# One block for a mixture-of-experts stage, and staged gather indices with spread padding in a graph attention stage

## The chip, the cores and the metric

The kernel runs on one core of a Trainium2 chip. The metric is the device time of one execution in microseconds (us). Engines are named as in the profile: PE is TensorE (PEld its weight loads), DVE VectorE, ACT ScalarE, POOL GpSimd, SP the engine that issues most plain DMAs.

## The reference, cut to what matters

Two graph layers follow each other, each with a residual and a layer norm. The first is a relational attention over 120,000 edges sorted by destination, 3750 nodes, 8 relations and 4 heads. The second is a graph convolution with a residual product, a top-2 mixture of 64 experts and a batch norm.

```python
feat_all = einsum('ni,rhid->rnhd', x, conv_weights)
el = sum(feat_all[typ, src] * attn_l[typ], -1)
er = sum(feat_all[typ, dst] * attn_r[typ], -1)
e = leaky_relu(el + er, 0.2)
alpha = softmax of e over the edges of each dst
h = segment_sum(alpha[..., None] * feat_all[typ, src], dst) + h_bias
x = layernorm(x + h)

h = x * rsqrt(deg_out)
m = segment_sum(h[src], dst) * rsqrt(deg_in)
z = m @ W_gc + b_gc + x @ W_res + b_res
vals, idx = top_k(z @ Wg + bg, 2);  gates = softmax(vals)
# each token goes to its two experts, at most 1024 tokens per expert
y = z + sum over its two experts of gate * (gelu(t @ w1[e] + b1[e]) @ w2[e] + b2[e])
x = layernorm(x + batchnorm(y) * gamma + beta)
```

## The kernel before, in words

Every stage is a block of its own: five programs, one for each engine, that meet only in semaphores. At a block's end its semaphores are cleared and a barrier holds all engines. The stages are setup, table, attention, norm, conv, gate, expert and output.

**Setup** reads source, destination and relation of the edges in blocks of 128 and fills what lies behind the last edge with padding: source 4095 (cut to 3749 for the table), a destination that belongs to no tile, and relation 0. It lists (block, tile of 128 destinations) pairs. The list has room for 1056 pairs in 44 chunks of 24; 1012 are used with these inputs (worked out from the destinations), and the 44 pairs behind them point at a block that is all padding. For each pair the 128 row numbers 8 * source + relation stand in a column of `fidx`.

**Table** writes the feature table: for each node and relation a row of 256 features and 4 source scores (1040 bytes).

**Attention** (`attention_phase`) runs over the 44 chunks. For each chunk GpSimd copies 24 columns of `fidx` into `gidx` (L668), waits for that copy, and then issues 24 indirect gathers of 128 table rows each (L675) into one of two buffers `gat`. Ahead of every eighth gather it waits for `mm_done`, so that the sums of the chunk before last have left the buffer. SP waits for all 24 gathers and tells VectorE (`gathered`), which forms the scores (L807). A chain over VectorE, TensorE and ScalarE follows: scores turned, maxima by scans, exponentials (ScalarE, L732 and L733), features scaled by them (VectorE L836, ScalarE L708), and sums by one-hot matmuls (TensorE, L992). Within that chain VectorE's order puts the scores of the next chunk behind the scaling of this one. TensorE runs a few idle matmuls (L984) in the gaps.

**Gate** (`gate_phase`) handles the 30 tiles of 128 tokens: logits, top two experts, rank of each token in its expert. GpSimd scatters the token numbers into a list with one slot per expert and rank (60 indirect writes, L1610), a list that the norm stage has filled with zeros, so that an empty slot names token 0. SP stores x2 tile by tile (L1587) and, when all 60 writes have landed, loads the list (L1590). VectorE also works out how many further tiles experts with more than 128 tokens need.

**Expert** (`expert_phase`) runs groups of four tiles, 16 groups for the 64 experts and then as many further groups as the routing needs (6 here, 88 tiles in all). SP loads w1 and w2 of a tile (512 KB each) into one of four buffers once the result that last used it is done (`y_ready`). GpSimd copies the index column (L1906) and gathers the tile's tokens (L1909), TensorE turns them (L2010), VectorE copies them out of PSUM (L1976), TensorE multiplies by w1 (L2023), ScalarE applies gelu (L1927), TensorE multiplies by w2 (L2032), VectorE copies the result (L1984) and ScalarE's queue stores it (L1934). Ahead of its first group VectorE works out the gate matrix and each token's output slots (L1957 to L1970), which only the output stage reads.

**Output** gathers each token's two result rows (GpSimd, L2118), adds them and the bias, and does both norms and the store.

## Time and profile before

| what | us |
|---|---|
| runs shown | 3177.89, 3161.96, 3162.26 (median 3162.26) |
| the profiled execution | 3177.2, span 3175.5 |
| busy in it: PE, PEld, DVE, ACT, POOL | 2547.0, 2069.5, 1970.1, 1401.3, 1391.8 |
| stages of it: setup and table | 0 to 346 |
| attention | 346 to 1842 |
| norm and conv | 1842 to 2503 |
| gate | 2503 to 2637 |
| expert | 2637 to 3014 |
| output | 3014 to 3175.5 |

The profiled execution took 3177.2 us, 1.7 us more than its span. Busy shares are means over stages that have different limits: VectorE's 1970.1 us and GpSimd's 1391.8 lie in different places, and what a change in one stage is worth is read from that stage's own rows.

### The profile page before, as it was taken

To read this page: it belongs to the slowest core of one execution; us is meant where nothing else is said; L and a number is where in the kernel's file an instruction comes from. 1 tells how busy PE (TensorE), PEld (TensorE's weight loads), DVE (VectorE), ACT (ScalarE), POOL (GpSimd) and SP (SyncE) were. 2 spreads that over 40 slices of the span, in tenths; PEclk is the share of its full clock that TensorE was granted. 3 is DMA by queue.
4 is the path that set the end of the run, shared out by engine and by line. 5 is a ranking of instruction groups with operands and counts; after the bars stand their busy time and mean duration, and the time that the engine had idled before them with its cause. 6 is when DMAs were issued, how large, how long until landed. Compare 5 with 4: busy or idle time off the path is not lost. (4 is left out here: it accounts for less than half of the span.)

```text
span 3175.5 us, 60698 instructions
## 1 busy us (share of the span) xinstructions
PE 2547.0 (80%) x18773; PEld 2069.5 (65%) x18774; DVE 1970.1 (62%) x4043; ACT 1401.3 (44%) x3279; POOL 1391.8 (44%) x1453
## 2 busy tenths in 40 slices
PE   1999577878788787797879524999999975999883
PEld 1455366666667676676767424999999745888732
DVE  6767566666666666666666458888888463222147
ACT  0333243444434344343434228999999421222202
POOL 1000477777777777777777460000000064222160
PEclk9999688888888888887887766999999987999955
DMA  6343333333333333333334810000000016999731
GB/s 195 122 159 154 115 98 97 97 99 99 99 99 98 97 98 96 96 97 96 101 97 93 65 48 1 0 0 0 0 0 0 14 40 209 329 331 330 261 97 52
DMA packets 166709, 331.63 MB, mean 104 GB/s; under 512 B 27962, under 2 KB 110151, under 8 KB 162567
## 3 DMA queue, kind: packets, MB, share of 16 engines
q0 software_dynamic: 61488, 165.33, 20.6%
q1 hardware_dynamic: 84582, 146.34, 13.4%
q10 hardware_dynamic: 20592, 19.41, 1.8%
q8 instruction: 21, 0.34, 0.0%
q14 instruction: 26, 0.20, 0.0%
HBM read 268.42 MB, written 62.56 MB: 104 GB/s over the span
## 5 line engine op out<-in xcount | busy, mean ns | idle before, releaser
L675 POOL DMA_INDIRECT gat<-feature_table,gidx x1056 | 1094.2, 1036 | 344.0 <-issue 297.4
L992 PE MATMUL pacc<-gat,hot 128*128 128x261 f32 x2112 | 599.1, 442 | 1.8 <-DVE gat L836 1.8
L992 PEld LDWEIGHTS pacc<-gat,hot 128*128 128x128 f32 x2112 | 455.7, 223 | 84.2 <-DVE gat L836 2.1
L1470 PE MATMUL p_dense<-h_parts,adj 128*128 128x256 bf16 x3960 | 489.8, 273 | 1.3 <-ACT adj L1418 1.3
L1470 PEld LDWEIGHTS p_dense<-h_parts,adj 128*128 128x128 bf16 x3960 | 363.8, 98 | 39.9 <-ACT adj L1418 1.5
L1409 ACT ACTIVATE low_wide<-step_low 128x1024 bf16 (+1 forms) x352 | 372.9, 1060 | 8.2 <-DVEq L1392 8.2
L960 PE MATMUL per<-er,hott 128*128 x2112 | 293.4, 287 | 26.0 <-ACT hott L696 26.0
L960 PEld LDWEIGHTS per<-er,hott 128*128 128x128 f32 x2112 | 285.0, 208 | 37.5 <-issue 33.6
L1361 DVE TENSOR_TENSOR hot_low<-low_wide,iota_wide 128x1024 bf16<-128x1024 bf16 x352 | 241.2, 685 | 44.8 <-PE p_adj L1459 32.0
L708 ACT ACTIVATE gat<-gat,ex 128x64 f32<-128x64 f32 x1056 | 264.4, 335 | 0.0
L836 DVE TENSOR_TENSOR gat<-gat,ex 128x768 f32<-128x768 f32 x264 | 249.9, 960 | 1.9 <-ACT ex L732 0.3
L1597 POOL MEMSET tri<- 128x128 bf16 x1 | 0.2, 204 | 567.5 <-POOLq L80 567.5
L846 DVE TENSOR_TENSOR acc<-acc,pacc 128x261 f32 x264 | 111.7, 423 | 220.6 <-PE pacc L992 176.5
L969 PE MATMUL psd<-ident,scores 128*96 128x128 f32 x44 | 18.8, 427 | 271.6 <-DVE scores L812 271.6
L696 ACT ACTIVATE hott<-pt 128x512 f32<-128x512 bf16 x264 | 155.5, 589 | 175.3 <-PE pt L950 175.2
L1363 DVE TENSOR_TENSOR hot_key<-step_key,iota_b 128x480 bf16<-128x480 bf16 x352 | 228.7, 650 | 0.0
L547 PE MATMUL pfeat<-conv_w,xt 128*128 128x512 f32 x480 | 220.2, 602 | 0.7 <-DVE xt L506 0.6
L1927 ACT ACTIVATE h<-phe,b1t 128x128 f32<-128x128 f32 x352 | 100.3, 368 | 244.1 <-PE phe L2023 244.1
L1418 ACT ACTIVATE adj<-p_adj 128x480 bf16<-128x480 f32 x352 | 201.1, 571 | 3.7 <-PE p_adj L1459 3.7
L969 PEld LDWEIGHTS psd<-ident,scores 128*96 128x96 f32 x44 | 6.6, 151 | 289.3 <-DVE scores L812 289.3
L714 ACT ACTIVATE sdrows<-psd 96x256 f32<-96x256 f32 x44 | 16.7, 379 | 395.7 <-PE psd L970 395.7
L2023 PE MATMUL phe<-xbt,w 128*128 128x128 f32 x1408 | 176.7, 279 | 15.9 <-DVE xbt L1976 15.9
(401 smaller groups left out, 4167.5 us busy)
## 6 DMA issues: line engine op xcount, KB each, us to landing
w<-in_L_gnn_w SPq DMA_DIRECT2D x176, 512.0 KB, 6.1
feature_table<-trow SPq DMA_DIRECT2D x30, 1040.0 KB, 3.9
gat<-feature_table,gidx POOLq DMA_INDIRECT x1056, 2.8
expert_rows<-yb ACTq DMA_DIRECT2D x88, 128.0 KB, 5.3
expert_rows<-zero_row ACTq DMA_DIRECT2D x15, 512.0 KB
token_rows<-x SPq DMA_DIRECT2D x6, 640.0 KB, 3.4
x_sb<-in_x SPq DMA_DIRECT2D x1, 3712.0 KB
out<-x_sb SPq DMA_DIRECT2D x5, 640.0 KB
```

Source lines behind the costliest of these rows:

```text
L547: last = nc.tensor.matmul(pfeat[:, q, :], xt[u][:, k, :], w[:, k, q * 512:(q + 1) * 512], start=(k == 0), stop=(k == 1))
L675: g.indirect_dma_start(gat[u][:, b, 0:FW], None, D.tab.rearrange("n (r f) -> (n r) f", f=FW), bass.IndirectOffsetOnAxis(ap=gidx[u][:, b:b ...
L708: last = a.activation(row, row, ACT.Copy, scale=ex[:, h, j:j + 1])
L836: v.tensor_tensor(gv, gv, ex[:, :, b:b + m].rearrange("p h (b o) -> p b h o", o=1) .to_broadcast([P, m, H, HD]), ALU.mult).then_inc(scaled, 1)
L960: last = t_.matmul(per[:, j // 16, (j % 16) * R * H:(j % 16 + 1) * R * H], hott[:, j, :], C.er[:, bass.ds(t, 1), :].rearrange("p o r -> p ...
L992: last = t_.matmul(pacc[:, n % 2, 0:GW], hot[u][:, G * n + j, :], gat[u][:, G * n + j, 0:GW], start=(j == 0), stop=(j == G - 1))
L1361: v.tensor_tensor(hotlow[q % NBK][:, :, :], lowx[q % NBK][:, :, :], iow[:, :, :], ALU.is_equal).then_inc(low_used, 1)
L1363: v.tensor_tensor(hotkey[q % NBK][:, :, :], col(cut(C.key, STEPS * k + Q * q, Q), KEY), across(iob[:, 0:KEY], Q), ALU.is_equal).then_inc(h ...
L1409: a.activation(lowx[slot][:, :, :], col(cut(C.low, Q * n, Q), P), ACT.Copy).then_inc(low_wide, 1)
L1418: a.activation(adj[u][:, :, QV * q:QV * q + QV], pb[:, q % NBK, 0:Q * KEY].rearrange("p (v h) -> p h v", h=NHI), ACT.Copy).then_inc(adj_re ...
L1470: last = t_.matmul(pd[:, u, 0:F], adj[u][:, hi, :], C.hp[:, hi, p, :], start=(hi == 0 and p == 0), stop=(hi == NHI - 1 and p == PARTS - 1))
L2023: last = t_.matmul(ph[:, u % 2, j * P:(j + 1) * P], w1[u][:, q, j * P:(j + 1) * P], xt[u][:, q, :], start=(q == 0), stop=(q == 1))
```

## The change

1. **Index copies.** GpSimd's copy into `gidx` and its wait for `mm_done` ahead of it go. ScalarE makes the copy as an activation: the first two chunks' at the start of the stage, and then chunk k+2's between the two exponentials of chunk k. GpSimd only waits for `idx_ready`, then for `mm_done` as before.
2. **Spread pads.** The padding's relation is 5 times the position in its block instead of 0, so that the 128 rows of a padding gather are 128 different table rows, and the empty slots of the token list name token 29 * partition instead of 0.
3. **One block.** The gate and expert stages become `moe_phase` without a barrier between them. SP requests the first four experts' weights as soon as it has requested the biases, ahead of the stores of x2. GpSimd itself waits for the list and the stores. The expert matmuls use the gate's PSUM tensors (px, pm, pw). The gate matrix and the slots are worked out in eight pieces, one in each of the first eight groups, behind the third copy of turned tokens; the gate matrix is made in place in `C.m`.

```diff
@@ -201,7 +201,7 @@
         def _(g):
             g.memset(raw[:, 0, :, :], PAD_SRC).then_inc(filled, 1)
             g.memset(raw[:, 1, :, :], PAD_DST).then_inc(filled, 1)
-            g.memset(raw[:, 2, :, :], 0).then_inc(filled, 1)
+            g.iota(raw[:, 2, :, :], [[0, NRG], [5, P]], base=0, channel_multiplier=0).then_inc(filled, 1)
...
         @block.gpsimd
         def _(g):
             with g.Fori(0, NCH // 2) as i:
                 for u in range(2):
                     k = 2 * i + u
-                    g.wait_ge(mm_done, NGR * k + 2)
-                    g.tensor_copy(gidx[u][:, :], C.fidx[:, bass.ds(k * CH, CH)]).then_inc(idx_ready, 1)
                     g.wait_ge(idx_ready, k + 1)
...
+            def indices(k, u):
+
+                a.activation(gidx[u][:, :], part(C.fidx, k, 0, CH), ACT.Copy).then_inc(idx_ready, 1)
...
                 a.activation(ex[:, :, :], exin[:, :, :], ACT.Exp).then_inc(ex_ready, 1)
+                if more2:
+                    indices(k + 2, u)
                 a.activation(gat[u][:, :, F:FW].rearrange("p b h -> p h b"), exin[:, :, :], ACT.Exp)
                 act.wait_ge(ex_ready, k + 1)
...
+            indices(0, 0)
+            indices(1, 1)
             act.sem_inc(hot_long, NGR)
...
-            g.memset(zi[:, :], 0).then_inc(zi_ready, 1)
+            g.iota(zi[:, :], [[0, NE * CAP // P]], base=0, channel_multiplier=N // P).then_inc(zi_ready, 1)
...
-def gate_phase(nc, C, D):
+def moe_phase(nc, C, D):
...
+        def further(eng, body):
+
+            eng.wait_ge(routes_ready, 1)
+            used = eng.value_load(C.used[0:1, 0:1], min_val=0, max_val=NXO)
+            with eng.Fori(0, NO) as i:
+                with eng.If(used > XG * i):
+                    body(i, NS)
...
             sp.dma_start(C.b2[:, :], D.b2).then_inc(b_loaded, 16)
+
+            def body(i, base):
+                for u in range(XG):
+                    if base:
+                        e = sp.value_load(C.expert[0:1, 0, bass.ds(XG * i + u, 1)], min_val=0, max_val=NE - 1)
+                    else:
+                        e = XG * i + u
+                    sp.wait_ge(y_ready, XG * (i + base) + u + 1)
+                    sp.dma_start(w1[u][:, :, :], D.w1[bass.ds(e, 1), :, :]
+                                 .rearrange("o (p c) h -> (o p) c h", c=2)).then_inc(w_loaded[u], 16)
+                    sp.dma_start(w2[u][:, :, :], D.w2[bass.ds(e, 1), :, :]
+                                 .rearrange("o (c p) f -> (o p) c f", p=P)).then_inc(w_loaded[u], 16)
+
+            body(0, 0)
             for b in range(NBT):
                 sp.wait_ge(z_read, TC * b + TC)
                 sp.dma_start(D.x2.rearrange("(t p) f -> p t f", p=P)[:, TC * b:TC * b + TC, :],
                              C.x2[:, TC * b:TC * b + TC, :]).then_inc(x2_stored, 16)
             sp.wait_ge(listed, 16 * 2 * NT)
             sp.dma_start(C.tok[:, 0:NE * CAP // P], D.list.rearrange("(p n) o -> p (n o)", p=P)).then_inc(list_loaded, 16)
-            sp.wait_ge(x2_stored, 16 * NBT)
-            sp.wait_ge(b_loaded, 32)
-            sp.wait_ge(list_loaded, 16)
+            with sp.Fori(0, NS - 1) as i:
+                body(i + 1, 0)
+            further(sp, body)
...
+            g.wait_ge(list_loaded, 16)
+            g.wait_ge(x2_stored, 16 * NBT)
+            g.sem_inc(x_turned, XG)
...
+            dve.sem_inc(routes_ready, 1)
+            dve.sem_inc(y_copied, 2)
+            c = Chain(dve, gm_ch)
+
+            def slot_sum(k):
+                c.link(v.tensor_reduce(far[:, k, :], gtmp[:, :, :], AX.X, ALU.add))
+
+            def slot_mask(k):
+                c.link(v.tensor_tensor(gtmp[:, :, :], C.m[:, k, :, :], across(C.toff[:, :], NT), ALU.mult))
+
+            def slots_out():
+                c.link(v.tensor_tensor(far[:, :, :], far[:, :, :], C.topf[:, :, :], ALU.subtract))
+                c.link(v.tensor_scalar(far[:, :, :], far[:, :, :], float(P), float(P * (NE - 1)),
+                                       ALU.mult, ALU.add))
+                c.link(v.scalar_tensor_tensor(far[:, :, :], C.rk[:, :, :], float(P), far[:, :, :], ALU.is_ge,
+                                              ALU.mult))
+                c.link(v.scalar_tensor_tensor(near[:, :, :], C.topf[:, :, :], float(P), C.rk[:, :, :], ALU.mult,
+                                              ALU.add))
+                c.link(v.tensor_tensor(near[:, :, :], near[:, :, :], far[:, :, :], ALU.add))
+                v.tensor_tensor(C.slot[:, :, :], near[:, :, :], C.ok[:, :, :], ALU.mult)
+
+            def weigh(k):
+                c.link(v.tensor_tensor(C.m[:, k, :, :], C.m[:, k, :, :], col(C.gate[:, k, :], NE), ALU.mult))
+
+            def weights_out():
+                c.link(v.tensor_tensor(C.m[:, 0, :, :], C.m[:, 0, :, :], C.m[:, 1, :, :], ALU.add))
...
+                turned(0)
+                turned(1)
+                turned(2)
+                if between:
+                    between()
+                result(0)
+                turned(3)
+                result(1)
+                result(2)
+                result(3)
+
+            body(0, 0, lambda: slot_mask(0))
+            body(1, 0, lambda: slot_sum(0))
+            body(2, 0, lambda: slot_mask(1))
+            body(3, 0, lambda: slot_sum(1))
+            body(4, 0, slots_out)
+            body(5, 0, lambda: weigh(0))
+            body(6, 0, lambda: weigh(1))
+            body(7, 0, weights_out)
+            with dve.Fori(0, NS - 8) as i:
+                body(i + 8, 0)
+            further(dve, body)
...
+            pe.sem_inc(y_ready, XG)
...
+            pe.wait_ge(b1t_copied, 1)
...
-            dve.sem_inc(y_copied, 2)
-            c = Chain(dve, gm_ch)
-            c.link(v.tensor_tensor(C.gm[:, :, :], C.m[:, 0, :, :], col(C.gate[:, 0, :], NE), ALU.mult))
-            c.link(v.tensor_tensor(gtmp[:, :, :], C.m[:, 1, :, :], col(C.gate[:, 1, :], NE), ALU.mult))
-            c.link(v.tensor_tensor(C.gm[:, :, :], C.gm[:, :, :], gtmp[:, :, :], ALU.add))
-            for k in range(2):
-                c.link(v.tensor_tensor(gtmp[:, :, :], C.m[:, k, :, :], across(C.toff[:, :], NT), ALU.mult))
-                c.link(v.tensor_reduce(far[:, k, :], gtmp[:, :, :], AX.X, ALU.add))
-            c.link(v.tensor_tensor(far[:, :, :], far[:, :, :], C.topf[:, :, :], ALU.subtract))
-            c.link(v.tensor_scalar(far[:, :, :], far[:, :, :], float(P), float(P * (NE - 1)), ALU.mult, ALU.add))
-            c.link(v.scalar_tensor_tensor(far[:, :, :], C.rk[:, :, :], float(P), far[:, :, :], ALU.is_ge,
-                                          ALU.mult))
-            c.link(v.scalar_tensor_tensor(near[:, :, :], C.topf[:, :, :], float(P), C.rk[:, :, :], ALU.mult,
-                                          ALU.add))
-            c.link(v.tensor_tensor(near[:, :, :], near[:, :, :], far[:, :, :], ALU.add))
-            c.link(v.tensor_tensor(C.slot[:, :, :], near[:, :, :], C.ok[:, :, :], ALU.mult))
...
-                t_.transpose(pg[0:NE, t % 2, 0:P], C.gm[:, t, :], C.ident[:, :]).then_inc(turned, 1)
+                t_.transpose(pg[0:NE, t % 2, 0:P], C.m[:, 0, t, :], C.ident[:, :]).then_inc(turned, 1)
...
-        gate_phase(nc, C, D)
-        expert_phase(nc, C, D)
+        moe_phase(nc, C, D)
```

## Rows read from the trace of the kernel before

**Rows 1.** The page, busy tenths of POOL in 40 equal slices.

```profile
POOL 1000477777777777777777460000000064222160
```

**Rows 2.** Waits of POOL: us in total, times, longest.

```profile
POOL gat L675 <- POOL gidx L668: 34.0, 42, 0.9
...
POOL gat L675 <- PE pacc L992: 12.6, 38, 0.8
```

**Rows 3.** Timeline of POOL at a chunk's end: start, us, what, idle before.

```profile
712.13 0.95 POOL L675 DMA_INDIRECT gat<-feature_table,gidx  x1 [0.30 <-issue]
...
713.07 0.22 POOL L668 COPY gidx<-fidx 128x24 int32 x1
...
714.10 0.98 POOL L675 DMA_INDIRECT gat<-feature_table,gidx  x1 [0.80 <-POOL gidx L668]
```

**Rows 4.** Windows by chunk: length; busy PE, PEld, DVE, ACT, POOL; PE clock, DMA share, GB/s.

```profile
347.36:385.67 38.31, 13.06 (x72) 12.50 (x72) 23.13 (x22) 6.58 (x12) 30.42 (x25) 0.50 0.31 84
...
874.51:906.89 32.38, 25.42 (x163) 21.53 (x163) 21.09 (x50) 13.58 (x41) 24.55 (x26) 0.89 0.36 99
...
906.89:938.78 31.89, 28.23 (x152) 23.79 (x153) 17.51 (x45) 13.24 (x40) 24.08 (x25) 0.68 0.37 100
...
1661.54:1695.68 34.14, 30.70 (x163) 25.65 (x163) 19.91 (x48) 13.68 (x41) 26.31 (x26) 0.71 0.34 94
...
1762.03:1795.00 32.97, 21.39 (x149) 18.49 (x150) 16.45 (x45) 12.38 (x37) 25.16 (x26) 0.77 1.00 80
```

**Rows 5.** Timeline of DVE: first step of three chunks' scores.

```profile
908.94 0.32 DVE L807 TENSOR_TENSOR scores<-gat,ersel 128x96 f32<-128x96 f32 x1 [4.20 <-SPq L687]
...
942.75 0.34 DVE L807 TENSOR_TENSOR scores<-gat,ersel 128x96 f32<-128x96 f32 x1
...
1811.68 0.32 DVE L807 TENSOR_TENSOR scores<-gat,ersel 128x96 f32<-128x96 f32 x1 [11.99 <-SPq L687]
```

**Rows 6.** DMA view, 1736 to 1800 us: packets, MB, share; issues, median landing.

```profile
q0 software_dynamic: 1849, 5.13, 97.9%
...
gat<-feature_table,gidx POOLq DMA_INDIRECT x44, 11.4
```

**Rows 7.** Timeline of all engines, gate to expert stage.

```profile
2632.10 0.34 SPq L1590 DMA_DIRECT2D token_of_slot<-token_list  x1
...
2636.81 2.16 DVE L1957 TENSOR_TENSOR gate_by_expert<-expert_masks,gate 128x1920 f32<-128x1920 f32 x1 [17.95 <-PEq L80]
...
2639.82 2.23 POOL L1909 DMA_INDIRECT xb<-token_rows,list  x1 [0.80 <-POOL list L1906]
...
2651.79 0.70 PE L2010 MATMUL pxe<-ident,xb 128*128 128x128 f32 x2 [3.31 <-DMA xb<-token_rows,list]
...
2654.44 0.76 DVE L1976 COPY xbt<-pxe 128x256 f32<-128x256 f32 x2 [0.69 <-DVE slot L1970]
...
2655.01 3.75 PE L2023 MATMUL phe<-xbt,w 128*128 128x128 f32 x16 [2.52 <-DVE xbt L1976]
```

**Rows 8.** Windows by stage, the expert and the output stage.

```profile
2665.00:3005.00 340.00, 326.63 (x2225) 304.70 (x2224) 67.67 (x169) 98.05 (x344) 94.08 (x161) 1.00 0.97 324
...
3015.00:3110.00 95.00, 81.18 (x150) 33.72 (x149) 41.56 (x93) 8.13 (x30) 57.04 (x60) 0.50 0.30 86
```

**Rows 9.** Timeline of POOL in the conv stage, a fill of 1024 columns.

```profile
1934.93 1.02 POOL L1348 IOTA iota_wide<- 128x1024 bf16 x1
```

**Rows 10.** Tile xb, the token gathers of the expert stage.

```profile
DMA to landing us min/median/max: 2.7/5.3/7.1
```

**Rows 11.** Timeline of POOL and DVE in the second group of experts.

```profile
2677.91 0.98 POOL L1909 DMA_INDIRECT xb<-token_rows,list  x1 [0.75 <-POOL list L1906]
...
2679.47 0.42 DVE L1984 COPY yb<-pye 128x256 f32<-128x256 f32 x1 [3.17 <-PE pye L2032]
```

**Rows 12.** Timeline of SP in the gate stage: biases, then stores of x2.

```profile
2503.75 0.55 SPq L1583 DMA_DIRECT2D b_rows<-in_L_gnn_b  x1
...
2523.19 78.29 SPq L1587 DMA_DIRECT2D token_rows<-x  x6
```

More of the change, by code:

```diff
@@ L719, in start, with chunk @@
                              ).then_inc(rows_copied, 1)
-            def chunk(k, u, more):
+            def chunk(k, u, more, more2):
                 if more:
@@ L1635, in _, with body, gelu, store @@
             for j in range(4):
-                a.activation(C.b1t[:, :, j], px[:, 0, j * NE:(j + 1) * NE], ACT.Copy)
+                last = a.activation(C.b1t[:, :, j], px[:, 0, j * NE:(j + 1) * NE], ACT.Copy)
+            last.then_inc(b1t_copied, 1)
             act.wait_ge(diff_ready, 1)
             a.activation(e1[:, :], e1[:, :], ACT.Exp).then_inc(e_ready, 1)
+            act.wait_ge(b1t_copied, 1)
+            def body(i, base):
+                def gelu(u):
+                    t = XG * (i + base) + u
+                    if base:
+                        e = act.value_load(C.expert[0:1, 0, bass.ds(XG * i + u, 1)], min_val=0, max_val=NE - 1)
+                    else:
+                        e = XG * i + u
+                    act.wait_ge(y_ready, t + 1)
+                    act.wait_ge(h_ready, t + 1)
+                    for j in range(4):
+                        last = nc.scalar.activation(h1[u][:, j, :], pm[:, u % 2, j * P:(j + 1) * P], ACT.Gelu,
+                                                    bias=C.b1t[:, bass.ds(e, 1), j])
+                    last.then_inc(g_ready, 1)
+                def store(u):
+                    t = XG * (i + base) + u
+                    act.wait_ge(y_copied, t + 3)
+                    act.dma_start(yrows[bass.ds(t, 1), :, :].rearrange("o p f -> (o p) f"), yb[u][:, :]
+                                  ).then_inc(y_stored[u], 16)
+                gelu(0)
+                gelu(1)
+                store(0)
+                gelu(2)
+                store(1)
+                gelu(3)
+                store(2)
+                store(3)
+            body(0, 0)
+            with act.Fori(0, NS - 1) as i:
+                body(i + 1, 0)
+            further(act, body)
+            stores = act.value_load(C.used[0:1, 1:2], min_val=16 * NS, max_val=16 * (NS + NO))
+            for u in range(XG):
+                act.wait_ge(y_stored[u], stores)
+            act.sem_inc(all_stored, 1)
         @block.vector
@@ L2022, in hidden @@
                         for q in range(2):
[L2023 to L2024 removed]
+                            last = t_.matmul(pm[:, u % 2, j * P:(j + 1) * P], w1[u][:, q, j * P:(j + 1) * P],
+                                             ext[u][:, q, :], start=(q == 0), stop=(q == 1))
                     last.then_inc(h_ready, 1)
@@ L2047, in body @@
                 result(3)
-            groups(pe, body)
+            body(0, 0)
+            with pe.Fori(0, NS - 1) as i:
+                body(i + 1, 0)
+            further(pe, body)
 def output_phase(nc, C, D):
```

221 lines of the change are left out of this document (68 added, 153 removed).

## The prediction

> **What bounds the kernel now.** I read the page first: its slices show that GpSimd is 70% busy, slice after slice, from the fifth to the twenty-second, which is the attention stage [rows 1]. An engine at 70% can still be the bound, so the next view is GpSimd's waits. In the whole run it waited 12.6 us in 38 pieces for the sums that free a gather buffer, 0.33 us a piece, and 34.0 us in 42 pieces for its own copy of the index column [rows 2]. The timeline at a chunk's end shows what 0.33 us means: every gather is followed by 0.30 us of issue, whoever is named, so GpSimd never stood still for TensorE; only the copy makes a bigger hole, 0.22 us of work and 0.80 us behind it [rows 3]. Gathers go out back to back for 44 chunks: GpSimd's issue is the bound of attention. The windows by chunk, 44 of them from one index copy to the next, give 31.9 to 34.1 us a chunk [rows 4]; from the first copy at 347.36 to the last at 1762.03 it is 32.9 on average. VectorE confirms it from the other side: it reaches the next chunk's scores and waits 4.20 us for the gathers, unless TensorE was at its lower clock for that chunk (clock 0.68), when it arrives 1.9 us after them and does not wait [rows 4, 5].
>
> The end of attention is different. In the last chunk's window the DMA share is 1.00 instead of 0.37 and the rate 80 instead of 100 GB/s [rows 4]. The DMA view from 1736 to 1800 us shows that it is the gathers themselves: 44 issues with a median landing of 11.4 us, at 97.9% of all engines' time [rows 6]. These 44 are the padding pairs, all 128 rows of which are one table row (source 3749, relation 0). The last scores start at 1811.68, 16.7 us after the window's end at 1795.0; in an undisturbed chunk it is 2.05 (908.94 after a window that begins at 906.89) [rows 4, 5].
>
> The gate's end is a third place. The list is requested at 2632.10; then come the barrier (VectorE starts at 2636.81, the first token gather at 2639.82, stretched to 2.23 us) and VectorE's slot chain, so that the first two turned tiles are copied at 2654.44 and the first expert matmul starts at 2655.01 [rows 7]. From there TensorE is busy 326.6 of 340 us at full clock: the expert stage is TensorE's, although the DMA share is 0.97 [rows 8]. The output stage runs wholly at clock 0.50 [rows 8].
>
> **The change part by part.** *Index copies on ScalarE, two chunks ahead.* Removed from GpSimd: 43 copies on the path (the first chunk's is only traded for one of ScalarE). From the copy's start to the next gather's start is 714.10 - 713.07 = 1.03 us; a plain gap is 0.30, so 0.73 goes per chunk, 43 x 0.73 = 31.2 us. The wait that stays, for an index written a chunk earlier, is not shown by the trace; the nearest rows are the gathers behind a satisfied wait for TensorE, 0.33 us [rows 2], so I take 0.73. Bounds: 0.22 if the 0.80 us gap stays and only the copy goes (9.5 us), 0.73 at the top. Added on ScalarE: one 128x24 activation a chunk between two exponentials, and its register work; no row has it, the bounds are 0 and the whole 1.03 us of GpSimd's copy, and I take 0.3. It delays scaling by that, and the sums and the next scores queue behind it; the cover is VectorE's wait of 4.20 us [rows 5]. That wait shrinks to about 3.2. Where it is already gone (11 of the 44 windows have a clock of 0.74 or less besides the first; two of them stand in [rows 4]), the scores come 0.3 + 0.73 later against the gathers, and the next chunk at the upper clock, 32.4 less 4.20 or 28.2 us of work, takes it up: nothing [rows 4, 5]. What is late next: still the gather.
>
> *Spread pads.* The pads' relation number becomes 0, 5, 10 ..., so a padding gather reads 128 rows. Then the last scores start 2.05 us after the last gather instead of 16.7: 14.6 us. Bounds 0 (still slow) and 14.6. The fill that writes these numbers takes an iota in place of a memset of the same 1024 columns; an iota of 1024 is 1.02 us in all [rows 9], so the loss lies between 0 and that, and I take 0.1 for it and the other iota, half as long: a fill that also writes every element once.
>
> *One block for gate and experts.* Three things leave the way to the first expert matmul: the barrier, the wait for the first weights, and the slot chain, which now goes in eight pieces behind the first eight groups. The list request at 2632.10 does not move. With the least landing of a gather, 2.7 us [rows 10], for the list too, it is there at 2634.8; GpSimd copies an index (0.2 us, 0.75 gap [rows 11]) and gathers at 2636.0 and, 1.93 later, at 2637.9; the second lands at 2640.6, is turned in 0.70 [rows 7], and the first expert matmul starts at 2641.4 instead of 2655.01: 13.6 us. Weights land long before. Everything behind (the first group at the lower clock, the table load, 16 us a group) moves with it. Bounds: 8.4, if the gather lands in the median 5.3 [rows 10], 2.6 later, and the list's landing and release take as much longer again; 15, if the index copy and its gap (1.2 us) are not seen either.
>
> *Where I cost nothing.* On GpSimd only the token gathers stand behind the new waits for the list and the stores of x2; those have landed long before the list. The eight first weight requests stand on SP's queue ahead of the stores of x2 and the list load; the first of those goes out at 2523.19, 19 us after the gate's first request at 2503.75 [rows 12], and 4.2 MB at the expert stage's 324 GB/s [rows 8] are 13 us: covered, at most a few us late on a store that nobody reads before the list. The slot pieces sit behind the third turned copy, where VectorE waits 3.17 us for the first result [rows 11]; the longest piece is 2.16, as the mask product at 2636.81 [rows 7]. The same row tells what it does to GpSimd: the token gather beside it took 2.23 instead of 0.98 [rows 7, 11]. These gathers are for the next group, about 10 us ahead of their use, so the 1.25 is hidden; without that cover it is 1.25 for each of five products, 6.3 us.
>
> The Trainium skill (SBUF — State Buffer, "Who interferes with whom") says that a VectorE instruction with two SBUF inputs contends with a GpSimd instruction that reads SBUF, and the second one blocks. By that rule spreading the slot work sets it against the token gathers; the trace agrees with the contention, 2.23 against 0.98 us, and by the rule without the cover the sum would be 6 us smaller.
>
> **Sum.** 31.2 + 14.6 + 13.6 - 0.1 = 59.3 us. The profiled execution took 3177.2 us (span 3175.5), so 3118 by its own time. The median of the runs shown is 3162.26, 14.9 lower, and one run stands at 3177.89; a likely place of those 15 us is the output stage, 95 us at clock 0.50 [rows 8], which at the upper level would be bound by GpSimd's 60 gathers (0.95 and 0.30 us each [rows 3], 75 us). The change does not touch that, so against the median I get 3162.3 - 59.3 = 3103. Within 0.5% (16 us) is what a measurement of this kernel cannot tell from no change.
>
> **Rivals.** *Output stage at the lower clock in the timed runs*: the same gains from 3177, 3118 us. For it: one run of three and the profiled one. *The gap stays behind the wait*: GpSimd saves 0.22 instead of 0.73, 9.5 + 14.6 + 13.6 = 38, 3124 us; against it the satisfied waits at 0.33. *The pads do not do what they are meant to*: a second padding gather reads the same 128 rows again, so if the slowness is one of few rows and not of one, 14.6 stays: 3118. *Port contention uncovered*: 3109. *The other side*: with ScalarE's extra step and shorter rests, TensorE is at its lower clock in nearly every chunk. Such a chunk takes 942.75 - 908.94 = 33.8 us of work [rows 5], 34.1 with the step, against 32.9 now: 44 x 1.2 = 53 us lost, 25 after the other gains, 3187 us. It decides only when more than about nine in ten chunks are low, the average then passing 32.9 + 28/44 = 33.5; now it is 11 of 44, and GpSimd would not be the bound from about seven in ten on.
>
> The Trainium skill (TensorE: Matmul & The Clock Gate, "Part 1: The HAM clock gate") ties the lower clock to TensorE having been idle. By it shorter rests make low chunks rarer, which speaks against the last rival; no row here shows a shorter rest.
>
> **How the numbers follow.** The forecast 3103 has 0.5, the output stage at the lower clock 0.22, the gap that stays 0.1, the pads 0.08, the port 0.05, the other side 0.03; 0.02 is left for no difference. The lower end of the range: GpSimd's chunks vary by 1 us with what VectorE does beside them (31.9 against 32.9 on average [rows 4]); a quarter of a us less in each of 44 is 11, which gives 3092. The upper end takes in 3118, 3124 and a little: 3127. Faster by over 0.5% has 0.95, within 0.5% 0.02, slower by over 0.5% 0.03.
>
> **What will show it.** GpSimd's timeline: no copy at a chunk's end and a gap of 0.30 there, about 32.2 us a chunk. The DMA share in the last two chunks about 0.37 and the last scores 2 us after the last gather. The first expert matmul about 10 us after the list's request (9.3 by the working above) instead of 22.9. I am wrong if GpSimd waits for sums or index, if the last gathers still land late, or if VectorE's wait for the gathers is gone in most chunks.

## The result and the profile after

The changed kernel took 3089.57 us (median of four runs, 3086.89 to 3093.42) against 3165.13 us of the kernel before on the same chip (four runs, 3161.96 to 3177.89). The ratio is 0.9755, with a 95% interval of 0.9725 to 0.9785: 75.6 us between the medians, where 59.3 were forecast, and 2.4 us below the lower end of the range. Between the two profiled executions it is more, 3177.2 to 3089.9.

The page of the kernel after, POOL's slices, the granted clock, and the costliest group (busy us, mean ns):

```profile
POOL 1000377777777777777777450000000064322260
PEclk9899778898988889888889858999999988999955
...
L679 POOL DMA_INDIRECT gat<-feature_table,gidx x1056 | 1067.3, 1011 | 628.4 <-ACT gidx L717 309.7
```

GpSimd still bounds attention, but a row that the sum took as fixed has moved: the same 1056 gathers are 1067.3 us of work, and before they were 1094.2 (mean 1036 ns). At a chunk's end the timeline of POOL shows no hole (the second row is the first gather of a chunk, against [rows 3]):

```profile
700.90 0.95 POOL L679 DMA_INDIRECT gat<-feature_table,gidx  x1 [0.30 <-issue]
702.15 0.95 POOL L679 DMA_INDIRECT gat<-feature_table,gidx  x1 [0.30 <-issue]
703.40 0.95 POOL L679 DMA_INDIRECT gat<-feature_table,gidx  x1 [0.30 <-issue]
```

Windows by chunk (length; busy PE, PEld, DVE, ACT, POOL; PE clock, DMA share, GB/s), four chunks of the middle and the last, against [rows 4]:

```profile
1110.77:1142.58 31.81, 24.84 (x163) 21.07 (x163) 21.10 (x50) 13.69 (x42) 24.50 (x25) 0.88 0.37 100
1142.58:1174.32 31.74, 25.84 (x163) 21.59 (x163) 21.31 (x50) 13.74 (x42) 24.43 (x25) 0.86 0.37 101
1174.32:1205.53 31.21, 25.48 (x163) 21.51 (x163) 21.02 (x50) 13.69 (x42) 23.90 (x25) 0.89 0.37 102
...
1236.67:1267.40 30.73, 25.05 (x163) 21.22 (x163) 21.19 (x50) 13.69 (x42) 23.42 (x24) 0.89 0.39 104
...
1705.67:1738.49 32.82, 25.80 (x163) 21.60 (x163) 21.14 (x50) 13.62 (x41) 25.51 (x24) 0.86 0.37 98
```

From 1110.77 six lengths (31.81, 31.74, 31.21, 31.14, 30.73, 30.92) come round again and again, all at a clock of 0.86 to 0.89. Behind the second chunk no chunk has a mean clock of 0.74 or less (a low-clock chunk); before there were 11. The last chunk has the DMA share of any other. The pads land like other gathers (DMA view from 1680 to 1740 us, against [rows 6]), and the last scores start at 1740.14, 2.89 us after the last gather's start instead of 17.43 (timeline of DVE, against [rows 5]):

```profile
q0 software_dynamic: 2112, 5.86, 36.8%
...
gat<-feature_table,gidx POOLq DMA_INDIRECT x43, 2.8
```

```profile
1740.14 0.32 DVE L813 TENSOR_TENSOR scores<-gat,ersel 128x96 f32<-128x96 f32 x1 [4.07 <-SPq L691]
```

The way from the list to the first expert result, timelines of SP, POOL, PE and DVE, against [rows 7]:

```profile
2557.65 0.98 POOL L1665 DMA_INDIRECT token_list<-token_id,list_at_i  x1 [0.30 <-issue]
...
2559.77 0.33 SPq L1645 DMA_DIRECT2D token_of_slot<-token_list  x1
...
2563.56 1.02 POOL L1684 DMA_INDIRECT xb<-token_rows,list  x1 [0.79 <-POOL list L1681]
...
2566.51 0.67 PE L2013 MATMUL pxg<-ident,xb 128*128 128x128 f32 x2 [21.29 <-DMA xb<-token_rows,list]
...
2567.22 0.42 DVE L1905 COPY xbt<-pxg 128x256 f32<-128x256 f32 x1 [20.64 <-PE pxg L2013]
...
2568.93 3.21 PE L2026 MATMUL pmg<-xbt,w 128*128 128x128 f32 x16
...
2573.29 2.46 POOL L1684 DMA_INDIRECT xb<-token_rows,list  x1 [0.76 <-POOL list L1681]
...
2576.84 0.42 DVE L1913 COPY yb<-pwg 128x256 f32<-128x256 f32 x1 [1.94 <-PE pwg L2035]
```

The first expert matmul comes 9.16 us after the list's request (before 22.91), and the first result copy 19.19 us after the last list write (before 33.78: 2629.98 to 2663.76). The output stage is as it was, clock 0.50 included (against [rows 8]):

```profile
2927.00:3022.00 95.00, 81.34 (x150) 33.87 (x150) 41.27 (x93) 8.10 (x30) 57.07 (x60) 0.50 0.30 86
```

Put together, the two profiled spans differ by 87.2 us:

| stretch | before | after | change |
|---|---|---|---|
| start to first gather | 348.43 | 349.48 | +1.05 |
| first to last gather | 1445.82 | 1387.77 | -58.05 |
| last gather to last scores | 17.43 | 2.89 | -14.54 |
| last scores to last list write | 818.30 | 817.51 | -0.79 |
| last list write to first result copy | 33.78 | 19.19 | -14.59 |
| first result copy to the end | 511.69 | 511.38 | -0.31 |

Of the 58.05, the gaps between gathers and the 43 copies on the path give 31.2, and the gathers themselves 26.8. Of these, 7.4 is that a plain gather (the commonest duration) takes 0.946 us instead of 0.953 (1056 of them). The other 19.4 is lengthening, the time by which some gathers last longer than a plain one.

### The profile page after: what moved, and what is told of

Same layout as the page of the kernel before. It is cut to its first block and busy times, and to the rows that moved or that the text cites. A ratio compares the mean times of both kernels' runs of the same rounds, so it can differ in the third digit from the quotient of the medians.

```text
span 3088.2 us, 60582 instructions
## 1 busy us (share of the span) xinstructions
PE 2495.1 (81%) x18773; PEld 2027.2 (66%) x18774; DVE 1961.8 (64%) x4043; ACT 1405.0 (45%) x3323; POOL 1356.1 (44%) x1409
## 5 line engine op out<-in xcount | busy, mean ns | idle before, releaser
L679 POOL DMA_INDIRECT gat<-feature_table,gidx x1056 | 1067.3, 1011 | 628.4 <-ACT gidx L717 309.7
L998 PE MATMUL pacc<-gat,hot 128*128 128x261 f32 x2112 | 591.0, 437 | 2.6 <-DVE gat L842 1.8
L966 PE MATMUL per<-er,hott 128*128 x2112 | 277.1, 277 | 26.0 <-ACT hott L700 26.0
L966 PEld LDWEIGHTS per<-er,hott 128*128 128x128 f32 x2112 | 268.1, 197 | 37.5 <-issue 33.6
L1730 ACT ACTIVATE h<-pmg,b1t 128x128 f32<-128x128 f32 x352 | 100.2, 368 | 243.0 <-PE pmg L2026 243.0
L2026 PE MATMUL pmg<-xbt,w 128*128 128x128 f32 x1408 | 175.0, 278 | 12.7 <-DVE xbt L1905 12.7
```

The lines of the kernel that those rows point to most:

```text
L679: g.indirect_dma_start(gat[u][:, b, 0:FW], None, D.tab.rearrange("n (r f) -> (n r) f", f=FW), bass.IndirectOffsetOnAxis(ap=gidx[u][:, b:b ...
L966: last = t_.matmul(per[:, j // 16, (j % 16) * R * H:(j % 16 + 1) * R * H], hott[:, j, :], C.er[:, bass.ds(t, 1), :].rearrange("p o r -> p ...
L998: last = t_.matmul(pacc[:, n % 2, 0:GW], hot[u][:, G * n + j, :], gat[u][:, G * n + j, 0:GW], start=(j == 0), stop=(j == G - 1))
L2026: last = t_.matmul(pm[:, u % 2, j * P:(j + 1) * P], w1[u][:, q, j * P:(j + 1) * P], ext[u][:, q, :], start=(q == 0), stop=(q == 1))
```

## The experiments

**The three edits alone.** The index copies: attention as in the changed kernel, all else as before.

```diff
-                    g.wait_ge(mm_done, NGR * k + 2)
-                    g.tensor_copy(gidx[u][:, :], C.fidx[:, bass.ds(k * CH, CH)]).then_inc(idx_ready, 1)
...
+                a.activation(gidx[u][:, :], part(C.fidx, k, 0, CH), ACT.Copy).then_inc(idx_ready, 1)
...
+                if more2:
+                    indices(k + 2, u)
```

> The kernel before with the index copies alone moved to ScalarE, two chunks ahead. What has to be explained: between the two profiles the chunk loop got 58 us shorter, of which 31 us are the copies and the hole behind them, and 27 us are gathers that last shorter (1094.2 us busy before, 1067.3 after). Theory A (the copy's absence is also what shortens the gathers: VectorE and TensorE rest less, so fewer chunks run at TensorE's lower clock, and VectorE's instructions fall elsewhere beside the gathers): gathers about 1070 us busy, at most two low-clock chunks behind the second, and 45 to 58 us faster than the kernel before. Theory B (the lengthening of gathers differs between executions or hangs on one of the other two edits): gathers still 1085 to 1100 us busy, about 31 us faster, as the forecast has it.

Measured: 3122.47 us against 3169.74, ratio 0.9849 (0.9826 to 0.9872). The group of the gathers on its page, and the last scores on VectorE's timeline:

```profile
L679 POOL DMA_INDIRECT gat<-feature_table,gidx x1056 | 1066.5, 1010 | 628.0 <-ACT gidx L717 308.4
```

```profile
1757.09 0.33 DVE L813 TENSOR_TENSOR scores<-gat,ersel 128x96 f32<-128x96 f32 x1 [13.22 <-SPq L691]
```

So theory A has its numbers: 1066.5 us of gathers, no low-clock chunk behind the second, the same six lengths in turn, a loop of 1386.95 us. The shorter gathers come with this edit alone. The pads, still on one row, now hold the end back 3.7 us longer (last gather at 1735.92), as GpSimd reaches them earlier and their landing does not get faster. The ratio is 48 us of gain, so the loop's typical gain in the timed runs is some 48 + 4 = 52 us rather than 58. The 75.6 us between the medians, less the 29.1 of the other two parts, leave 46.5 for it.

The spread pads alone:

```diff
-  g.memset(raw[:, 2, :, :], 0).then_inc(filled, 1)
+  g.iota(raw[:, 2, :, :], [[0, NRG], [5, P]], base=0, channel_multiplier=0).then_inc(filled, 1)
```

> The kernel before with the padding pairs' relation numbers alone spread. The forecast: 14.6 us faster, last scores about 2 us after the last gather, all else as before. If the gathers' length is a matter of this edit (theory B's second half), their busy time falls from 1094 to about 1070 us here, and the gain is about 40 us. If their length only differs between executions, this kernel, whose chunk loop is that of before, shows it: a busy time other than 1094 by 10 us or more. Theory A: 1090 to 1098 us.

Measured: 3157.24 us, ratio 0.9952 (0.9933 to 0.9970), so 15 us. Last gather and last scores on the timelines of POOL and DVE, and the page's group of the gathers:

```profile
1793.44 0.94 POOL L675 DMA_INDIRECT gat<-feature_table,gidx  x1 [0.30 <-issue]
...
1796.43 0.33 DVE L807 TENSOR_TENSOR scores<-gat,ersel 128x96 f32<-128x96 f32 x1 [5.41 <-SPq L687]
```

```profile
L675 POOL DMA_INDIRECT gat<-feature_table,gidx x1056 | 1092.5, 1035 | 343.9 <-issue 297.4
```

As forecast, 2.99 us; the gathers are as long as before. A plain one takes 0.947 here, yet the sum is 1092.5: the shorter plain gather is not what carries the gain.

Gate and experts as one block, alone (the list is still filled with zeros):

```diff
-  gate_phase(nc, C, D)
-  expert_phase(nc, C, D)
+  moe_phase(nc, C, D)
```

> The kernel before with the gate and the experts alone made one block (weights early, slot work spread; the list is still filled with zeros). The forecast: 13.6 us faster; the profiled pair has the first result copy 14.6 us earlier against the last list write. The rival, that the filling of the list with spread tokens does part of it: 1 to 3 us less than 14.6. The chunk loop is that of before: theory A says 1090 to 1098 us of gathers and about ten low-clock chunks again.

Measured: 3157.67 us, ratio 0.9945 (0.9923 to 0.9967), so 17 us. Last list write and first result copy, timelines of POOL and DVE:

```profile
2623.83 0.98 POOL L1659 DMA_INDIRECT token_list<-token_id,list_at_i  x1 [0.30 <-issue]
...
2643.05 0.42 DVE L1907 COPY yb<-pwg 128x256 f32<-128x256 f32 x1 [1.94 <-PE pwg L2029]
```

19.22 us, as in the changed kernel: the iota in the list's fill does nothing for the start of the experts. The gathers took 1085.1 us in this execution with the loop of before, 9 less than in the first profile: that much differs between these profiles with the same loop, but not 27. The three ratios multiply to 0.975; the edits add up.

**Which part of the block does it.** All slot pieces ahead of the first group:

```diff
-            body(0, 0, lambda: slot_mask(0))
-            body(1, 0, lambda: slot_sum(0))
+            slot_mask(0)
+            slot_sum(0)
...
+            weights_out()
+            body(0, 0)
+            body(1, 0)
```

> The changed kernel with all eight slot pieces in one go ahead of the first expert group. VectorE stands idle for 20.6 us there, from the gate's last instruction at 2546.6 to the first turned tile at 2567.2, while GpSimd writes the list, and the pieces are 16.7 us. Theory 'hidden': the first result copy comes as early as in the changed kernel (19.2 us behind the last list write), so spreading the pieces bought nothing once the barrier was gone: 0 to 1 us. Theory 'contention': GpSimd's list writes are what the start of the experts hangs on, and the five products of two inputs lengthen some of them by 1.2 to 1.5 us each, as they do with gathers: 5 to 8 us slower, with list writes of 2.2 us and more in the profile.

Measured: 3102.23 us, ratio 0.9790 (0.9778 to 0.9803). Timelines of DVE and POOL while the list is written:

```profile
2553.17 2.16 DVE L1882 TENSOR_TENSOR gm_tmp<-expert_masks,more_before 128x1920 f32<-128x1920 f32 x1
...
2553.39 2.79 POOL L1665 DMA_INDIRECT token_list<-token_id,list_at_i  x1 [0.31 <-issue]
...
2555.36 2.15 DVE L1879 TENSOR_REDUCE slot_far<-gm_tmp 128x30 f32<-128x1920 f32 x1
...
2556.48 0.98 POOL L1665 DMA_INDIRECT token_list<-token_id,list_at_i  x1 [0.30 <-issue]
```

Both theories hold in their part: the first result copy is 18.97 us after the last list write, so the chain itself is hidden; but the list is written 7.0 us more slowly (60 writes 65.8 us instead of 58.8), as the contention theory said. Here that stands on the path; the span is 11.7 us longer in all, 2.6 of it in the loop. The pair of rows is the cleanest sight of the cause: the write beside a product of two tiles lasts 2.79 us; the next one, beside a reduction of one tile that takes VectorE just as long, 0.98. All five products have such a write beside them, of 1.89 to 2.89 us.

The weights requested late:

```diff
-            body(0, 0)
             for b in range(NBT):
...
             sp.wait_ge(listed, 16 * 2 * NT)
...
+            body(0, 0)
             with sp.Fori(0, NS - 1) as i:
```

> The changed kernel with the first group's eight weight requests moved behind the list load, where they go out at about 2560.3 to 2564 us of its span. The first expert matmul is at 2568.9 there. A weight lands 5.9 us after its request in the middle of the stage. If requesting early is what counts: the first expert matmul comes later by up to 4 us, and the first group's later experts wait too. If the barrier and the slot chain were the whole delay: within 1 us of the changed kernel in the profile, 'the same' in the times.

Measured: 3093.08 us, ratio 0.9761 (0.9748 to 0.9774); list request at 2566.31. First token gather on POOL and its use on PE:

```profile
2570.16 1.02 POOL L1684 DMA_INDIRECT xb<-token_rows,list  x1 [0.79 <-POOL list L1681]
...
2576.94 0.67 PE L2013 MATMUL pxg<-ident,xb 128*128 128x128 f32 x2 [25.18 <-DMA xb<-token_rows,list]
```

The first expert matmul (2578.46) is 12.15 us after the list's request, 3.0 more, and the first result copy 3.4 later. It does not wait for weights: the first token gather is used 6.8 us after its issue, 2.95 in the changed kernel. From 2566 to 2577 us the plain DMAs' queue, with the weights in it, fills 85% of the DMA engines' time. Requesting early keeps these 4.2 MB off the engines while the first tokens are gathered. Of the block's 14.6 us, 3.4 is that. By subtraction 11.2 is the barrier with the chain behind it; no run parts these two. In the times the 3.4 cannot be told from nothing.

**What lengthens the gathers.** In the changed kernel, behind the first chunk, gathers last 60 us longer than 1032 times 0.946. Put down each lengthened gather to the one-hot or scaling on VectorE's timeline that covers most of it, and 24 us stand beside the one-hots (the expectation has 29), 34 beside the scaling, about 1 elsewhere. Both read two tiles of SBUF. The same trace has the other side: 44 gathers stand beside the reduction of one tile (`ersel`, 1.53 us), and none of them takes more than 0.949 us. Two runs swap one of the two for an instruction of one tile input:

```diff
-                v.tensor_tensor(hotb[:, G * n:G * n + G, :], col(part(C.locf, k, G * n, G), P),
-                                across(C.iota[:, :], G), ALU.is_equal).then_inc(hot_ready, 1)
+                for j in range(G * n, G * n + G):
+                    last = v.tensor_scalar(hotb[:, j, :], C.iota[:, :], part(C.locf, k, j, 1), None, ALU.is_equal)
+                last.then_inc(hot_ready, 1)
```

> The changed kernel with VectorE's one-hots made block by block from one tile and a column of scalars (24 instructions of one tile input a chunk) instead of six products of two tile inputs. In the changed kernel the lengthened gathers lose 60 us behind the first chunk, and some 29 us of it stands beside the one-hots. Theory 'two inputs' (a gather lasts longer beside a VectorE instruction with two tile inputs): the lengthening falls to 25 to 40 us and the chunk loop gets 20 to 35 us shorter, unless VectorE becomes the bound: a 128x128 instruction of this kind took 0.285 us in the setup, so the 24 are 6.8 us in place of 4.1, and VectorE's wait for the gathers, 2.9 us in most chunks, shrinks to 0 to 1. Theory 'any VectorE work': lengthening as before, 55 us and more, and a loop as long or longer.

```diff
-                    v.tensor_tensor(gv, gv, ex[:, :, b:b + m].rearrange("p h (b o) -> p b h o", o=1)
-                                    .to_broadcast([P, m, H, HD]), ALU.mult).then_inc(scaled, 1)
+                    v.tensor_scalar(gv, gv, ex[:, 0, b:b + 1], None, ALU.mult).then_inc(scaled, 1)
```

> The changed kernel with VectorE's scaling of the gathered rows by one scalar per row (that of the first head for all four), an instruction of one tile input, in place of the product with the weights of all heads; so the output is not the reference's. The other half of the lengthening stands beside these products. Theory 'two inputs': the lengthening falls from 60 to about 30 us or less. Theory 'any VectorE work': it stays at 50 or more, less what shorter instructions take off.

The second of them leaves out most of the weights: one scalar per row, that of one head and one pair, scales all that the instruction covers. The page's gather group and two chunk windows of the first:

```profile
L679 POOL DMA_INDIRECT gat<-feature_table,gidx x1056 | 1046.9, 991 | 773.5 <-ACT gidx L717 307.8
```

```profile
786.48:824.67 38.19, 32.69 (x165) 27.16 (x165) 22.48 (x69) 15.32 (x49) 23.32 (x24) 0.73 0.32 85
...
968.17:999.56 31.39, 26.88 (x180) 22.36 (x179) 27.20 (x75) 13.70 (x42) 24.07 (x25) 1.00 0.37 98
```

In this profile lengthening fell to 41 us, and 4 of it stand beside the one-hots. The theory of two inputs held (the version below shows it again, for three of the six), and the kernel lost: VectorE's chunk became longer, its wait for the gathers went to 0 in most chunks, and TensorE at 0.73 made chunks of 38 us. Executions went from 3114.8 to 3216.1 us (the ratio 0.9864, 0.9805 to 0.9922, is that of the two shortest; the profile is of the longest, so its low chunks are not read as typical). Even the shortest is 25 us above the changed kernel's median. The second run, a single execution, took 3070.5 us: gathers 1047.9, lengthening again 41 instead of 60, beside the scaling 18 instead of 34. The shorter instruction alone (0.764 against 0.958 us) would leave 27 of the 34; on the other hand 18 is not nothing, so an instruction of one tile input and a column of scalars is not free of it.

**What makes that lengthening differ.** The index copy back on GpSimd, a chunk ahead, unwaited:

```diff
+  if b == 2 * G + 1 and not (last and q == 3):
+      g.tensor_copy(gidx[(q + 1) % 4][:, :], part(C.fidx, k + 1, 0, CH)).then_inc(idx_ready, 1)
```

> The changed kernel with the index copy back on GpSimd, but a chunk ahead (between the ninth and tenth gather of a chunk, into one of four buffers), so that no gather waits for it. If the whole 1.03 us of before is the copy with the wait behind it: each copy costs 0.2 us and a plain gap of at most 0.3, so 44 x 0.2 to 0.5 = 9 to 22 us slower than the changed kernel. If GpSimd pays 0.8 us behind any copy, waited for or not: 44 x 0.7 = 31 us slower. On the gathers: theory A in the form 'VectorE's place beside the gathers' expects no low-clock chunks and gathers of 1060 to 1080 us here, since the hole at the chunk's end is gone; a busy time near 1094 would say that it is the copy itself.

Measured: 3116.10 us, ratio 0.9834 (0.9806 to 0.9862). Timeline of POOL around a copy, and the page's group:

```profile
713.81 1.02 POOL L684 DMA_INDIRECT gat<-feature_table,gidx  x1 [0.31 <-issue]
714.84 0.21 POOL L683 COPY gidx<-fidx 128x24 int32 x1
715.21 1.00 POOL L684 DMA_INDIRECT gat<-feature_table,gidx  x1 [0.16 <-issue]
```

```profile
L684 POOL DMA_INDIRECT gat<-feature_table,gidx x1056 | 1089.0, 1031 | 316.2 <-issue 301.3
```

Neither price came: the copy hides in the gap, 0.37 between two gathers instead of 0.30, so 43 of them are 3 us. The hole of before was the wait. Yet the loop is 24.9 us longer than the changed kernel's, for the gathers take 21.7 more. Next a hole without a copy, at each chunk's start:

```diff
+  g.memset(blank[:, :], 0).then_inc(blanked, 1)
   g.wait_ge(idx_ready, k + 1)
+  g.wait_ge(blanked, k + 1)
```

> The changed kernel (indices from ScalarE) with a small fill of an unused tile on GpSimd at each chunk's start, and the next gather waiting for it, so that the hole of about 1 us at the chunk's end is back but nothing is copied. Direct price as in the kernel before: 44 x 0.7 = 31 us. Theory 'place' (the hole shifts VectorE's and TensorE's work against the gathers, and with that the regular order of the changed kernel is lost): gathers 1085 to 1100 us busy, loop 50 to 60 us longer than the changed kernel's. Theory 'copy' (only a GpSimd instruction that reads a tile does that): gathers at 1067 to 1073, loop 31 us longer.

Measured: 3137.24 us, ratio 0.9886 (0.9859 to 0.9913). Timeline of POOL at a chunk's start, and the page's group:

```profile
712.57 0.14 POOL L675 MEMSET blank<- 128x24 int32 x1
713.63 0.95 POOL L683 DMA_INDIRECT gat<-feature_table,gidx  x1 [0.92 <-POOL blank L675]
```

```profile
L683 POOL DMA_INDIRECT gat<-feature_table,gidx x1056 | 1080.3, 1023 | 349.0 <-issue 305.5
```

The loop is 45.3 us longer: 32 for the holes, 13 for the gathers, between the two theories' figures. Last, 20 idle matmuls a chunk, in the kernel before and in the changed one:

```diff
+  for _ in range(20):
+      t_.matmul(psd[:, 256:504], identb[:, :], idle[:, :], start=True, stop=True)
   turn_scores(k + 1)
```

> The kernel before with 20 idle matmuls more in each chunk, put where TensorE waits for the next chunk's scores (3 us at the upper clock), so that its rest there is some 3 us instead of 6.5; the index copy stays on GpSimd. Theory 'clock' (the index edit shortens the gathers because TensorE rests less, falls to the lower clock less often and VectorE keeps a steadier place beside the gathers): far fewer low-clock stretches, gathers near 1070 us busy instead of 1094, about 20 us faster than before. Theory 'copy' (it is the copy and the hole behind it that set VectorE and GpSimd against each other, whatever the clock does): clock up, gathers still 1085 or more, within 8 us of before. If the idle matmuls are late for the scores, the kernel is slower.

> The changed kernel with the same 20 idle matmuls. It has 1067 us of gathers and one low-clock stretch in most chunks. Theory 'clock': with no low stretch left every chunk is like the next, and the lengthening settles at one value, so the loop is some 0 to 15 us shorter. Theory 'copy': the gathers keep their 1067 within 8 us. Either way VectorE waits longer for the gathers, as GpSimd is the bound.

Measured: before with them 3180.51 us (ratio 1.0037, 1.0022 to 1.0052), the changed kernel with them 3119.38 (0.9839, 0.9826 to 0.9852), 30 slower than without. Of the latter, two neighbouring chunks, TensorE's timeline in the first, and the group:

```profile
644.61:677.27 32.66, 25.91 (x192) 22.08 (x189) 21.42 (x51) 13.74 (x42) 25.35 (x24) 0.99 0.36 98
677.27:709.07 31.80, 28.59 (x154) 24.03 (x155) 17.74 (x46) 13.61 (x42) 24.48 (x25) 0.69 0.38 101
```

```profile
670.75 2.28 PE L1042 MATMUL psd<-idle_in,identb 128*128 128x248 bf16 x20
679.90 0.45 PE L975 MATMUL psd<-ident,scores 128*96 128x128 f32 x1 [6.87 <-DVE scores L818]
```

```profile
L679 POOL DMA_INDIRECT gat<-feature_table,gidx x1056 | 1095.1, 1037 | 631.1 <-ACT gidx L717 311.6
```

The edit did not do what it was for: at the upper clock everything ahead of it is earlier, the idle matmuls are done in 2.28 us and TensorE rests 6.87 all the same; a chunk at 0.99 is followed by one at 0.69. The order of six is gone and the gathers are at 1095.1, without any copy or hole on GpSimd. So theory 'copy' falls. Theory 'clock' is not put to the test by these two runs: in the kernel before, the idle matmuls raised the mean clock from 0.862 to 0.873, but 12 chunks behind the second were still low against 11, and the gathers stayed at 1093.2. The run with the unwaited copy decides more. Its eleven chunks from 929 to 1285 us are all at 0.86 to 0.88; two neighbours of them:

```profile
1123.66:1155.45 31.79, 24.86 (x163) 21.13 (x163) 21.06 (x50) 13.58 (x41) 24.61 (x26) 0.88 0.37 101
1155.45:1188.50 33.05, 25.85 (x163) 21.59 (x163) 21.41 (x50) 13.63 (x41) 25.89 (x25) 0.86 0.36 97
```

TensorE and VectorE are as busy, and the clock is as high, as in the first two of the changed kernel's six (31.81 and 31.74 us). Yet the lengthening is 1.7 and 3.0 us in turn, where the changed kernel has 1.3 in the mean. So gathers can be longer for eleven chunks in a row with no low-clock chunk among them: the granted clock at the time is not what sets it.

**A version from this.** Half of the one-hots from one tile input, those that met most gathers:

```diff
+  if n in (1, 3, 4):
+      for j in range(G * n, G * n + G):
+          last = v.tensor_scalar(hotb[:, j, :], C.iota[:, :], part(C.locf, k, j, 1), None, ALU.is_equal)
+      last.then_inc(hot_ready, 1)
+  else:
...
```

> The changed kernel with half of the one-hots (the second, fourth and fifth of a chunk's six) made from one tile input, 12 instructions in place of 3 products. By the run with all six so made, VectorE's chunk gets 1.5 us longer instead of 3.1, within the 2.9 us that it waits for the gathers in most chunks. In the changed kernel 23 us of lengthening stand beside these three. If the gathers beside the other products keep their place: loop 15 to 23 us shorter than the changed kernel's, gathers near 1045 us busy, and the fastest version here. If the places move (as they did with idle matmuls, a hole, or a copy) the products that are left meet more gathers: lengthening 50 us or more, and no gain. If the rest of 1.4 us is too little when TensorE's clock is low: low-clock chunks of 33 us and more, as with all six, and slower.

Measured: 3088.45 us against 3172.29, ratio 0.9727 (0.9702 to 0.9751). The page's group and one chunk's window:

```profile
L679 POOL DMA_INDIRECT gat<-feature_table,gidx x1056 | 1059.6, 1003 | 627.8 <-ACT gidx L717 312.9
```

```profile
762.89:793.28 30.39, 27.16 (x148) 22.86 (x149) 17.14 (x53) 12.48 (x37) 23.08 (x25) 0.68 0.39 105
```

The lowest ratio here of a kernel that computes all, but its interval meets that of the changed kernel. Put down to the VectorE instruction that covers most of each gather, 2 us of lengthening are left beside the three swapped one-hots, of over 20. The other three went from 1 to 6, another 6 stand beside a scan of two tiles (`bwd`) that had next to none, and the scaling went from 34 to 37. The places moved, and 7.7 us of gathers stayed as gain.

## Why the prediction was right or wrong

**What bounds attention**: right. GpSimd's back-to-back gathers bound it before and after; ScalarE's copy is never waited for behind the start.

**Index copies**: right in price, 0.73 a chunk (the holes gave 31.2 us; 43 x 0.73 is 31.4, not the 31.2 of the sum), and the gap behind the satisfied wait is 0.30 as taken. The rival 'gap stays' is dead; the run with the unwaited copy shows that the wait alone made the gap.

**The step that failed** is the term of the loop as a whole: '43 x 0.73 = 31.2 us' took the gathers' own durations as fixed, with 'a quarter of a us less in each of 44' only as the edge of the range. Measured, the loop gave 58 us between the profiles and some 46 to 52 in the timed runs; the gathers' share of it is 26.8 between the profiles, 0.6 us a chunk. A gather's duration is not its own: beside a VectorE instruction with two tile inputs it can be longer (up to 2.09 us in the changed kernel), and which gathers meet one depends on where the two engines stand to each other. I had read this contention from a token gather (2.23 against 0.98 us [rows 7, 11]) and used it for the slot pieces alone, not for the 1056 gathers that bound the kernel.

**The clock**: I costed ScalarE's step against low-clock chunks at nothing and gave a rival 'nearly every chunk low'. The opposite came, 11 such chunks became none. The rule of the Trainium skill that I weighed there (TensorE: Matmul & The Clock Gate, "Part 1: The HAM clock gate"), that idleness brings the lower clock, pointed the right way. Rows bear it out as far as TensorE's rest ahead of the scores is 5.2 us in most chunks after, and 6.4 or more in over half of those before. They go no further: nine rests of 6.4 us and more in the changed kernel brought no low-clock chunk. The idle matmuls show that it is no recipe: with them that rest is 4.5 us or less in most chunks, and 12 (before) and 11 (changed kernel) were low.

**Spread pads**: right, 14.5 us against 14.6. In the fast loop they are worth 18.3 (the run with the index copies alone has 21.2 us between last gather and last scores, the changed kernel 2.9). The two iotas cost 0.08 us more than the memsets (1.00 against 0.95, 0.55 against 0.52), about the 0.1 that I took.

**One block**: right to a us, 14.6 against 13.6; first expert matmul 9.16 us after the request against 9.3 by the working, which takes 1.2 us for the index copy and its gap where its own rows give 0.95. Off the mark inside: I named the barrier, the weights and the chain as equals; the weights' part is 3.4 us, and by way of the token gathers. The slot pieces do lengthen a token gather (one, 2.46 us) and that is hidden, as costed: from the first result copy to the end takes what it took. 'Uncovered contention' as a rival came true only where the chain was put beside the list writes, 7.0 us against the 6.3 worked out. The Trainium skill (SBUF — State Buffer, "Who interferes with whom") has the two-input rule. The rows of the run with the slot pieces first agree with it, 2.79 beside the product and 0.98 beside the reduction.

**The step from the profiled time to the median**: not borne out. I put the 15 us between runs of the kernel before into the output stage's clock. That stage is at 0.50 in every profile here, also where the profiled execution was the shortest of its kernel (3117.92 us with the index copies alone). What does differ between profiles of the same loop is the gathers (1085.1 to 1094.2 us in three). No profile shows one of the shorter executions of the kernel before, so what they had is open.

**Open**: why the changed kernel falls into a regular order of six chunks with little lengthening, and why a copy, a hole and idle matmuls each take it out. The runs show that it is so, in four profiles with this loop unchanged (1066.5 to 1072.1 us; in two of them one low-clock chunk breaks the order for a while) and three disturbed ones (1080.3 to 1095.1). No run sets the place of VectorE directly. Open too is what makes a plain gather 0.946 us instead of 0.953, 7.4 of the 26.8: it is 0.946 with the index copies alone, but 0.947 with the pads alone, and 0.954 with the block alone.

## What to carry to other kernels

Where a row of identical instructions bounds a stage, look at the spread of their durations first: a mean of 1036 ns over a plain 953 is a second cost, and its cause stands on another engine's timeline. Taking a small wait off the bounding engine can then be worth more than the wait, and a harmless filler elsewhere can cost more than it does itself. VectorE work of two tile inputs is best kept away from GpSimd's indirect DMAs where a stage hangs on these; moved into a stretch where VectorE is idle but GpSimd's writes are the bound, it costs (7.0 us here) where it stood free before.

## What was not expected of the hardware

A GpSimd copy that nobody waits for costs 0.07 us between two gathers, one with a wait behind it 0.73. A one-tile reduction leaves a list write (0.98 us beside 2.15 us of it) or a gather (at most 0.949 us beside 1.53) alone; a product of 2.16 us adds 0.9 to 1.9 us to a list write. And 4.2 MB of weights, requested from 3.5 us ahead of the first token gather on, take the time from its issue to its use from 2.95 to 6.8 us.
